# A depthwise convolution's taps between TensorE, VectorE and ScalarE: another split, another accumulator, another order

## Chip, cores, metric

The kernel runs on one core of a Trainium2 chip. The metric is the device time in microseconds, the median of several executions. Beside it there is one profiled execution of the same kernel, from which every row below comes.

## What is computed

The input x is one image of 192 channels and 128 x 128 points in float32. The reference, cut to what matters:

```python
# x: (1, 192, 128, 128)
xn  = layernorm over channels, twice, then * ln_w + ln_b
qkv = einsum('bchw,oc->bohw', xn, w_qkv)                  # 576 channels
qkv = depthwise 3x3 convolution of qkv with w_dw, padding SAME
q, k, v = split(qkv, 3); each times spatial_interaction
q, k = q / |q|, k / |k|                                   # norms over all 16384 points
attn = softmax(einsum('bhcn,bhdn->bhcd', q, k) * temperature)   # 8 heads of 24 channels
x = x + w_proj @ (attn @ v)
t = tokens(x)
t = t + top-2-of-4 expert FFN(layernorm(t))               # 192 -> 768 -> 192, gelu
```

## The kernel before

The kernel has two phases, one behind the other, each a block in which every engine runs its own stream of instructions, ordered against the others by semaphores alone. Only the first phase is touched by the change. It reads x, normalises it, computes qkv and the convolution of q and k, and sums the 192 x 192 products of q and k and their squares. (The convolution of v, the attention output and the experts come in the second phase.)

The first phase walks over the image in NB = 32 steps of ROWS = 4 image rows, 512 points. It is a software pipeline: in step i the engines work on several tiles at once, and each engine's `step(i)` is the list of what it issues, in order.

- For tile b = i + 2: TensorE transposes x to token-major (`tp` banks), ScalarE copies it into `xtok` (L542, L544), VectorE takes moments (`bn_stats`, L650, and `bn_aggr`, L666), GpSimd computes `rs_all`, the inverse standard deviation, by seven operations on 128x4 elements, two of them powers (L439 to L446).
- For tile a = i + 1: ScalarE normalises xtok into `tn` with four activations (L569), one for each row, with scale `rs_all` and bias `nb`. nb = -mean * rs_all is one VectorE operation on 128x4 elements (L658). A fifth activation doubles the last 64 channels (L573, semaphore tn_dup).
- For tile i: TensorE transposes tn back to channel-major, ScalarE and VectorE split the result into a rounded part and a rest (`xh_a`, `xl_a`, `x_c`; VectorE's two subtractions are L638 and L640, semaphore lo_ok). TensorE computes z = w_qkv @ x in five groups of output channels, `z(i, 0)` to `z(i, 4)`, through the two banks `zb`; ScalarE copies z 0 to 2 (q and k, 384 channels, three groups ct of 128) into the window `zwin[i % 2]` (L479), and z 3 and 4 into `zv`, which is stored.
- For tile n = i - 1: the 3x3 convolution of the three groups ct, as nine shifted multiply-adds ("taps") of 128 partitions x 512 points. Taps 0 and 1 are TensorE products with a diagonal matrix (`dw(n, ct)`, L725) into one of two PSUM banks `db`. Taps 2 to 7 are VectorE scalar_tensor_tensor operations (L625), one chain for each ct: five read the bank and write it again, the last one reads the bank and writes `acc` in SBUF. Tap 8 is computed by ScalarE into `last_tap` (L495). GpSimd adds acc and last_tap (L422) and multiplies by the spatial factor into `qs` (L425, semaphore qs_ok): two 128x512 operations for each ct, six a step.
- For tile m = i - 2: ScalarE sums the squares of qs (`square`, L520); TensorE transposes qs (`q_tr`, L741), ScalarE copies the result (`copy_q`, L470), TensorE multiplies q by k (`gram`, L753).

The order on VectorE, in `step(i)`, before: five taps of (n, 0); the two subtractions; the last tap of ct 0; four taps of ct 1; the moments of b; five taps of ct 1 and ct 2; nb of a; tap (2, 3); the aggregates of b; taps (2, 4) and (2, 5). `tap(n, ct, k)` waits for the tap before it in its own chain through `dw_l[ct]`. On TensorE: the transposes of tn; dw(n, 1); q_tr 0; the transposes of x for b (they wait for lo_ok); q_tr 1; gram 0; dw(n, 2); then z 0 to z 3 with q_tr and gram between; dw(i, 0) for the next step; z 4. `dw` of a ct waits until the bank it writes is free: before, until the last tap of the chain that used the bank is done.

In a few steps near the start and the end (`PIECES_AT`) pieces of the experts' weights are split too: ScalarE rounds each (L582), GpSimd computes the rest (L458), and SP stores both; a piece's buffer is free when the store of an earlier one has landed.

Whole tiles have 512 points; the tile n = 0 has 384, and the tile n = 32, which holds the last image row alone, 128.

## Time and profile before

| | us |
|---|---|
| median of 3 runs | 2011.33 |
| lowest, highest | 2010.43, 2011.7 |
| time of the profiled execution | 2010.43 |
| its span in the trace | 2008.7 |

Over the whole span TensorE (PE) is busy for 1814.1 us (90%), VectorE (DVE) 1397.1 (70%), ScalarE (ACT) 1274.3 (63%), GpSimd (POOL) 1127.7 (56%). These shares mix phases with different limits. The first phase fills about 50 to 620 us, so a question about it has to be put to that stretch: the views below are each cut to a window of time. A row of a timeline gives start and length; consecutive equal instructions are drawn together, with their count. A row of a group gives count, busy time, mean duration of one, and the idle time ahead of them with what ended it. Lengths of neighbouring instructions of one engine overlap a little, so that the time an instruction costs in a row of others is the distance of starts, not its length.

### The profile page before, as it was taken

How to read it: one execution, taken by the hardware profiler on the slowest of the kernel's cores; microseconds unless marked ns; L12 is line 12 of the kernel's file. 1: busy time of each engine (PE TensorE's matmuls, PEld its weight loads, DVE VectorE, ACT ScalarE, POOL GpSimd, SP SyncE). 2: the span in 40 equal slices, each digit the busy share in tenths (PEclk: the TensorE clock that was granted, in tenths of full speed). 3: DMA queues.
4: the chain of work that ended last, by engine and by line, in shares of the span. 5: the costliest groups of instructions: out<-in, count | busy, mean ns of one | idle time of the engine just before them, and what ended most of it. 6: DMA issues, size and time to landing. Idle time of an engine off the chain costs nothing.

```text
span 2008.7 us, 35796 instructions
## 1 busy us (share of the span) xinstructions
PE 1814.1 (90%) x9716; PEld 1484.0 (74%) x9716; DVE 1397.1 (70%) x3410; ACT 1274.3 (63%) x2468; POOL 1127.7 (56%) x1083
## 2 busy tenths in 40 slices
PE   4799999999785999598999999999999999999955
PEld 3566666666554667488989989899899888888844
DVE  4799999999785457576676676776766755555532
ACT  3687777777673444275666666666667667667622
POOL 3666666666663003577666666767676666444320
PEclk9899999999896999799999999999999999999977
DMA  4453333233343788677878888888887887666569
GB/s 103 140 156 93 93 86 90 87 91 89 99 118 102 227 271 257 235 229 202 230 211 230 222 221 222 224 220 216 227 211 195 251 209 191 169 163 180 129 185 333
DMA packets 254467, 361.97 MB, mean 180 GB/s; under 512 B 27496, under 2 KB 184040, under 8 KB 254312
## 3 DMA queue, kind: packets, MB, share of 16 engines
q1 hardware_dynamic: 191656, 278.59, 46.5%
q0 software_dynamic: 50880, 60.59, 15.0%
q10 hardware_dynamic: 11776, 20.98, 3.0%
q8 instruction: 67, 1.10, 0.2%
q14 instruction: 88, 0.72, 0.1%
HBM read 222.76 MB, written 137.30 MB: 179 GB/s over the span
## 4 chain that ended last, share of the span: by engine, by line
PE 55%; DMA 4%; POOL 3%; DVE 3%; issue 2%; ACT 1%; SPq 1%; POOLq 0%; DVEq 0%; ACTq 0%
PE bank L1791 21%; PE bank L1807 14%; PE bank L1808 6%; PE bank L1774 6%; PE bank L1834 4%; PE bank L1826 3%; DMA xn<-acc_scratch 2%; POOL xs_scratch L1235 2%; POOL acc_scratch L1250 1%; DMA vc_scratch<-yo 1%; DMA xs<-xs_scratch 1%; PE bank L1856 0%; DMA acc_scratch<-yo,tix 0%; DVE hl L1745 0%; ACT L1301 0%
## 5 line engine op out<-in xcount | busy, mean ns | idle before, releaser
L1250 POOL DMA_INDIRECT acc_scratch<-yo,tix x268 | 438.6, 1636 | 305.1 <-DVE yo L1632 239.2
L1791 PE MATMUL bank<-x_all,w1b 128*128 128x512 f32 x2010 | 548.9, 402 | 1.0 <-ACT hf L1301 1.0
L1807 PE MATMUL bank<-w_hl,hh 128*128 x1608 | 495.4, 360 | 7.0 <-DVE hl L1745 6.1
L1301 ACT ACTIVATE hf<-bank,b_col 128x512 f32<-128x512 f32 x402 | 277.1, 689 | 335.0 <-PE bank L1791 334.9
L1745 DVE TENSOR_TENSOR hl<-hf,hh 128x512 fp32r<-128x512 f32 x402 | 277.3, 690 | 272.7 <-ACT hh L1304 272.5
L1808 PE MATMUL bank<-w_hl,hl 128*128 x1608 | 404.7, 252 | 0.0
L1791 PEld LDWEIGHTS bank<-x_all,w1b 128*128 128x128 f32 x2010 | 348.1, 188 | 55.2 <-ACT hf L1301 1.4
L625 DVE SCALAR_TENSOR_TENSOR bank<-zwin,wdw,bank 128x512 f32<-128x512 f32 (+2 forms) x495 | 360.6, 734 | 29.1 <-PE bank L725 19.3
L1807 PEld LDWEIGHTS bank<-w_hl,hh 128*128 128x128 f32 x1608 | 301.9, 188 | 41.4 <-issue 11.2
L1808 PEld LDWEIGHTS bank<-w_hl,hl 128*128 128x128 f32 x1608 | 306.0, 190 | 17.4
L1235 POOL DMA_INDIRECT xs_scratch<-xn,idx x256 | 261.9, 1023 | 85.0 <-issue 75.6
L1304 ACT ACTIVATE hh<-hf 128x512 fp32r<-128x512 f32 x402 | 254.0, 632 | 12.7
L422 POOL TENSOR_TENSOR last_tap<-acc,last_tap 128x512 f32<-128x512 f32 (+2 forms) x99 | 125.2, 1265 | 180.2 <-ACT last_tap L495 147.3
L725 PE MATMUL bank<-zwin,diag 128*128 128x512 f32 (+2 forms) x396 | 185.0, 591 | 8.0 <-POOL zwin L454 7.5
L1774 PE MATMUL bank<-x_all,w1b 120*96 120x512 f32 x381 | 122.5, 416 | 12.1 <-issue 9.0
L425 POOL TENSOR_TENSOR qs<-last_tap,s_bc 128x512 f32<-128x512 f32 (+2 forms) x99 | 123.5, 1248 | 7.8
L1627 DVE SCALAR_TENSOR_TENSOR yo<-bank,wt,b2w 128x192 f32<-128x192 f32 x268 | 104.4, 410 | 29.9 <-PE bank L1808 29.9
L1311 ACT ACTIVATE b2w<-b2b,wt 128x192 f32 x268 | 118.1, 440 | 0.0
L725 PEld LDWEIGHTS bank<-zwin,diag 128*128 128x128 f32 x396 | 71.3, 196 | 58.7 <-issue 53.1
L1632 DVE SCALAR_TENSOR_TENSOR yo<-bank,wt,yo 128x192 f32<-128x192 f32 x268 | 103.7, 407 | 0.0
L479 ACT ACTIVATE zwin<-bank,bz 128x512 f32<-128x512 f32 x96 | 66.2, 689 | 55.7 <-PE bank L767 55.7
L1256 POOL TENSOR_TENSOR rstd<-mv,pw 128x4 f32<-128x4 f32 x32 | 6.6, 207 | 166.2 <-DVE mv L1427 165.7
(260 smaller groups left out, 2988.0 us busy)
## 6 DMA issues: line engine op xcount, KB each, us to landing
w1b<-w1s_scratch SPq DMA_DIRECT2D x134, 768.0 KB, 5.2
xs<-xs_scratch SPq DMA_DIRECT2D x67, 522.0 KB, 6.1
xtok_scratch<-xtok SPq DMA_DIRECT2D x32, 384.0 KB, 2.7
v_scratch<-zv SPq DMA_DIRECT2D x64, 192.0 KB
vc_scratch<-yo ACTq DMA_DIRECT2D x64, 192.0 KB, 3.8
vd<-vc_scratch SPq DMA_DIRECT2D x64, 192.0 KB
xtok<-xtok_scratch SPq DMA_DIRECT2D x32, 384.0 KB, 7.1
acc_scratch<-x SPq DMA_DIRECT2D x32, 384.0 KB, 5.4
```

The source lines that it names most:

```text
L422: nc.gpsimd.tensor_tensor(last_tap[:, ct, lo:hi, :], acc[:, ct, lo:hi, :], last_tap[:, ct, lo:hi, :], ALU.add).then_inc(lt_p, 1)
L625: nc.vector.scalar_tensor_tensor(out=acc[:, ct, lo:hi, :] if last else bank, in0=zwin[n.par][:, ct, ky + lo:ky + hi, kx:kx + W], scalar=wd ...
L725: last = nc.tensor.matmul(db[(n.par + ct) % 2][:, lo * W:hi * W].rearrange("p (r w) -> p r w", w=W), diag[:, ct, k, :], zwin[n.par][:, ct, ...
L1235: nc.gpsimd.indirect_dma_start(xs_dram, bass.IndirectOffsetOnAxis(ap=idx[:, h, b * NT + t:b * NT + t + 1], axis=0), src, None).then_inc(st ...
L1250: nc.gpsimd.indirect_dma_start(acc_dram, bass.IndirectOffsetOnAxis(ap=tix[:, J % 4, t:t + 1], axis=0), yo[:, J % YN, t, :], None, compute_ ...
L1301: nc.scalar.activation(hf[:, k % 3, :], lb[k % 2][:, :], ACT.Gelu, bias=b1_col[:, bass.ds(exp_of[J] * CH + k, 1)]).then_inc(gelu, 1)
L1304: nc.scalar.activation(hh[:, k % 3, :], hf[:, k % 3, :], ACT.Copy).then_inc(hh_ok, 1)
L1745: nc.vector.tensor_tensor(hl[:, k % 3, :], hf[:, k % 3, :], hh[:, k % 3, :].bitcast(FP32), ALU.subtract).then_inc(hl_ok, 1)
L1774: last = nc.tensor.matmul(cb[u % 4][0:MV, :].rearrange("p (b w) -> p b w", w=W), w[:, kx, :], v[:, :, kx:kx + W], start=(n == 0), stop=(n ...
L1791: last = nc.tensor.matmul(lb[k % 2][:, :], w[:, q, :], v[:, J % 2, :], start=(i == 0), stop=(i == 4))
L1807: nc.tensor.matmul(yb[t][:, 0:2 * C], hh[:, k % 3, cols], w, start=(k == 0), stop=False, skip_group_check=True)
L1808: last = nc.tensor.matmul(yb[t][:, 0:C], hl[:, k % 3, cols], w[:, 0:C], start=False, stop=(k == CH - 1), skip_group_check=True)
```

## The change

The change does five things in the first phase.

1. Tap 2 of ct 0 moves from VectorE to TensorE (`PE_TAPS`, `DVE_TAPS`): TensorE has 3, 2, 2 taps, VectorE 5, 6, 6.
2. A VectorE chain accumulates in `acc`, in SBUF. Its first tap reads the PSUM bank and writes acc, the others read acc and write acc. Before, all but the last wrote the bank. The first tap waits for qs_ok of the tile before (which frees acc), which before only the last tap did.
3. The bank of `dw` is therefore free after the first tap of its chain, and TensorE waits for that one.
4. nb and its semaphore go. The normalisation of xtok into tn, four operations of 128x192, moves from ScalarE (activation with scale and bias) to VectorE (tensor_scalar: subtract the mean, multiply by rs_all).
5. The orders change. VectorE: three taps of ct 0 ahead of the subtractions (`HEAD_START`), then taps of ct 1 and ct 0 in turn, then of ct 1 and ct 2 in turn, the moments, tap (2, 3), the four normalisations, tap (2, 4), the aggregates, tap (2, 5). ScalarE: all three squares in a row before copy_q 0; the copies of z 0 to z 3 in a row behind copy_q 3 and act_tap 2. TensorE: dw(n, 0) at the head of step i instead of dw(i, 0) ahead of z 4 in the step before; gram 3 ahead of z 2.

```diff
--- before.py
+++ after.py
@@ -45,10 +45,10 @@
 GV = C // 2 // CV
 KV, MV = CV * (RV + 2), CV * RV
 
-PE_TAPS = [[0, 1], [0, 1], [0, 1]]
-DVE_TAPS = [[2, 3, 4, 5, 6, 7], [2, 3, 4, 5, 6, 7], [2, 3, 4, 5, 6, 7]]
+PE_TAPS = [[0, 1, 2], [0, 1], [0, 1]]
+DVE_TAPS = [[3, 4, 5, 6, 7], [2, 3, 4, 5, 6, 7], [2, 3, 4, 5, 6, 7]]
 POOL_TAP = 8
-HEAD_START = 5
+HEAD_START = 3
 CX = C + E
 CY = CX + E
 C3 = 3 * C + E
@@ -174,7 +174,6 @@
             stat = sb(p1, "stat", [128, 2, ROWS, 6])
             mv = sb(p1, "mv", [128, 2, ROWS, 2])
             small = sb(p1, "small", [128, 6, ROWS])
-            nb = sb(p1, "nb", [128, ROWS])
             gw = sb(p1, "gw", [128, 2, E])
             gwc = sb(p1, "gwc", [128, 2, E])
             wph = sb(p1, "wph", [128, 4, PIECE], F32R)
@@ -225,7 +224,7 @@
             bn_ok = sem("bn_ok")
             stats = sem("stats")
             r_link, r_ok = sem("r_link"), sem("r_ok")
-            nb_ok, tn_ok, tn_dup = sem("nb_ok"), sem("tn_ok"), sem("tn_dup")
+            tn_ok, tn_dup = sem("tn_ok"), sem("tn_dup")
             ac_t = sem("ac_t")
             hi_ok, lo_ok = sem("hi_ok"), sem("lo_ok")
             z_t, z_a = sem("z_t"), sem("z_a")
@@ -511,26 +510,21 @@
                         nc.scalar.activation(zwin[i.par][:, :, 0:2, 1:W + 1], zwin[1 - i.par][:, :, 4:6, 1:W + 1],
                                              ACT.Copy).then_inc(carry, 1)
                     n = i - 2
-
-                    def square(ct):
-                        if n.within(0, NB):
-                            lo, hi = slots(n)
+                    if n.within(0, NB):
+                        lo, hi = slots(n)
+                        for ct in range(QK):
                             act.wait_ge(qs_ok, QK * n.val + ct + 1)
                             wait(act, sq_ok, QK * n.val + ct)
                             nc.scalar.activation(junk[:, lo * W:hi * W], qs[:, n.par, ct, lo:hi, :].rearrange("p r w -> p (r w)"),
                                                  ACT.Square, accum_out=nrm[:, ct, bass.ds(n.val, 1)]).then_inc(sq_ok, 1)
-
-                    def row_q(t):
-                        if n.within(0, NB):
-                            copy_q(n, t)
-
-                    def tap(ct):
-                        if (i - 1).within(0, NB):
-                            act_tap(i - 1, ct)
-
-                    row_q(0)
-                    square(0)
-                    row_q(1)
+                        copy_q(n, 0)
+                    if (i - 1).within(0, NB):
+                        act.wait_ge(z_a, 5 * min(i.val, NB) if i.static else 5 * i.val)
+                        act_tap(i - 1, 0)
+                    if n.within(0, NB):
+                        copy_q(n, 1)
+                    if (i - 1).within(0, NB):
+                        act_tap(i - 1, 1)
                     b = i + 2
                     if b.within(0, NB - 1):
                         for k in (0, 1):
@@ -538,40 +532,22 @@
                             if k == 0:
                                 wait(act, st_xt[b.par], 16 * b.half)
                                 wait(act, tn_ok, b.val - 1)
-                                wait(act, bn_ok, b.val - 1)
                             nc.scalar.activation(xtok[:, b.par, 2 * k:2 * k + 2, 0:CA],
                                                  tp[k][:, 0:2 * CA].rearrange("p (r c) -> p r c", c=CA), ACT.Copy)
                             nc.scalar.activation(xtok[:, b.par, 2 * k:2 * k + 2, CA:C],
                                                  tp[k][:, 2 * CA:2 * C].rearrange("p (r c) -> p r c", c=CB),
                                                  ACT.Copy).then_inc(xt_a, 1)
+                    if n.within(0, NB):
+                        copy_q(n, 2)
+                        copy_q(n, 3)
                     if (i - 1).within(0, NB):
-                        act.wait_ge(z_a, 5 * min(i.val, NB) if i.static else 5 * i.val)
-                    tap(0)
+                        act_tap(i - 1, 2)
                     if i.within(0, NB - 1):
-                        copy_z(i, 0)
-                    row_q(2)
-                    square(1)
-                    if i.within(0, NB - 1):
-                        copy_z(i, 1)
-                    row_q(3)
-                    tap(1)
-                    if i.within(0, NB - 1):
-                        copy_z(i, 2)
-                    tap(2)
-                    if i.within(0, NB - 1):
-                        copy_z(i, 3)
-                    a = i + 1
-                    if a.within(0, NB - 1):
-                        act.wait_ge(nb_ok, a.val + 1)
-                        wait(act, ac_t, 2 * a.val)
-                        act.wait_ge(xt_a, 2 * a.val + 2)
-                        for t in range(ROWS):
-                            last = nc.scalar.activation(tn[:, t, 0:C], xtok[:, a.par, t, 0:C], ACT.Identity, bias=nb[:, t:t + 1],
-                                                        scale=rs_all[:, bass.ds(a.val * ROWS + t, 1)])
-                        last.then_inc(tn_ok, 1)
-                        act.wait_ge(tn_ok, a.val + 1)
+                        for ct in range(4):
+                            copy_z(i, ct)
+                    if (i + 1).within(0, NB - 1):
+                        act.wait_ge(tn_ok, (i + 1).val + 1)
                         nc.scalar.activation(tn[:, :, C:256], tn[:, :, CA:C], ACT.Copy).then_inc(tn_dup, 1)
-                    square(2)
                     if i.within(0, NB - 1):
                         copy_z(i, 4)
                     for n, g in pieces_of(i):
@@ -614,17 +590,17 @@
 
                     lo, hi = slots(n)
                     ky, kx = divmod(DVE_TAPS[ct][k], KX)
-                    bank = db[(n.par + ct) % 2][:, lo * W:hi * W].rearrange("p (r w) -> p r w", w=W)
+                    a = acc[:, ct, lo:hi, :]
                     if k == 0:
+                        wait(dve, qs_ok, QK * (n.val - 1) + ct + 1)
                         dve.wait_ge(dw_t, QK * n.val + ct + 1)
+                        before = db[(n.par + ct) % 2][:, lo * W:hi * W].rearrange("p (r w) -> p r w", w=W)
                     else:
                         dve.wait_ge(dw_l[ct], n_dve[ct] * n.val + k)
-                    last = k == n_dve[ct] - 1
-                    if last:
-                        wait(dve, qs_ok, QK * (n.val - 1) + ct + 1)
+                        before = a
                     nc.vector.scalar_tensor_tensor(
-                        out=acc[:, ct, lo:hi, :] if last else bank, in0=zwin[n.par][:, ct, ky + lo:ky + hi, kx:kx + W],
-                        scalar=wdw[:, ct, DVE_TAPS[ct][k]:DVE_TAPS[ct][k] + 1], in1=bank, op0=ALU.mult, op1=ALU.add).then_inc(dw_l[ct], 1)
+                        out=a, in0=zwin[n.par][:, ct, ky + lo:ky + hi, kx:kx + W],
+                        scalar=wdw[:, ct, DVE_TAPS[ct][k]:DVE_TAPS[ct][k] + 1], in1=before, op0=ALU.mult, op1=ALU.add).then_inc(dw_l[ct], 1)
 
                 def step(i):
                     n, a, b = i - 1, i + 1, i + 2
@@ -640,9 +616,13 @@
                         nc.vector.tensor_tensor(x_c[CB:128, 0, :], tp[1][CB:128, :], x_c[CB:128, 0, :].bitcast(FP32), ALU.subtract)\
                             .then_inc(lo_ok, 1)
                     if has_n:
-                        tap(n, 0, HEAD_START)
-                        for k in range(4):
+                        for k in range(n_dve[0] - HEAD_START):
                             tap(n, 1, k)
+                            tap(n, 0, k + HEAD_START)
+                        for k in range(n_dve[0] - HEAD_START, n_dve[1]):
+                            tap(n, 1, k)
+                            if k + 1 < n_dve[1]:
+                                tap(n, 2, k - (n_dve[0] - HEAD_START))
                     if b.within(0, NB - 1):
                         dve.wait_ge(xt_a, 2 * b.val + 2)
                         wait(dve, r_ok, 2 * b.val - 2)
@@ -650,15 +630,16 @@
                             last = nc.vector.bn_stats(stat[:, b.par, t, :], xtok[:, b.par, t, 0:C])
                         last.then_inc(bn_ok, 1)
                     if has_n:
-                        for ct, k in ((1, 4), (2, 0), (1, 5), (2, 1), (2, 2)):
-                            tap(n, ct, k)
+                        tap(n, 2, 3)
                     if a.within(0, NB - 1):
-                        wait(dve, tn_ok, a.val)
+                        wait(dve, ac_t, 2 * a.val)
                         dve.wait_ge(r_ok, 2 * a.val + 2)
-                        nc.vector.scalar_tensor_tensor(out=nb[:, :], in0=mv[:, a.par, :, 0], scalar=-1.0,
-                                                       in1=rs_all[:, bass.ds(a.val * ROWS, ROWS)], op0=ALU.mult, op1=ALU.mult).then_inc(nb_ok, 1)
+                        for t in range(ROWS):
+                            last = nc.vector.tensor_scalar(tn[:, t, 0:C], xtok[:, a.par, t, 0:C], mv[:, a.par, t, 0:1],
+                                                           rs_all[:, bass.ds(a.val * ROWS + t, 1)], ALU.subtract, ALU.mult)
+                        last.then_inc(tn_ok, 1)
                     if has_n:
-                        tap(n, 2, 3)
+                        tap(n, 2, 4)
                     if b.within(0, NB - 1):
                         dve.wait_ge(bn_ok, b.val + 1)
                         nc.vector.memset(pause[:, 0:1], 0.0)
@@ -666,7 +647,6 @@
                             last = nc.vector.bn_aggr(mv[:, b.par, t, :], stat[:, b.par, t, :])
                         last.then_inc(stats, 1)
                     if has_n:
-                        tap(n, 2, 4)
                         tap(n, 2, 5)
 
                 def setup():
@@ -719,7 +699,7 @@
 
                     if ct == 2 or not (n.static and n.val == 0):
                         last_n, last_ct = (n, 0) if ct == 2 else (n - 1, ct + 1)
-                        pe.wait_ge(dw_l[last_ct], n_dve[last_ct] * (last_n.val + 1))
+                        pe.wait_ge(dw_l[last_ct], n_dve[last_ct] * last_n.val + 1)
                     for k, tap in enumerate(PE_TAPS[ct]):
                         ky, kx = divmod(tap, KX)
                         last = nc.tensor.matmul(db[(n.par + ct) % 2][:, lo * W:hi * W].rearrange("p (r w) -> p r w", w=W),
@@ -770,6 +750,8 @@
                 def step(i):
                     n, m = i - 1, i - 2
                     has_i, has_n, has_m = i.within(0, NB - 1), n.within(0, NB), m.within(0, NB)
+                    if has_n:
+                        dw(n, 0)
                     if has_i:
                         pe.wait_ge(tn_dup, i.val + 1)
                         wait(pe, xt_a, 2 * min(i.val + 2, NB) if i.static else 2 * i.val + 4)
@@ -810,15 +792,10 @@
                     if has_m:
                         q_tr(m, 3)
                         gram(m, 2)
+                        gram(m, 3)
                     if has_i:
                         z(i, 2)
-                    if has_m:
-                        gram(m, 3)
-                    if has_i:
                         z(i, 3)
-                    if i.within(0, NB):
-                        dw(i, 0)
-                    if has_i:
                         z(i, 4)
 
                 def setup():
```

## Rows read from the trace of the kernel before

**Rows 1.** Windows: length, busy us of PE, PEld, DVE, ACT, POOL; clock, DMA, GB/s:
```profile
133.75:492.26 358.51, 329.02 (x1662) 224.82 (x1661) 349.49 (x632) 283.38 (x630) 225.30 (x274) 1.00 0.31 91
526.69:552.16 25.47, 15.63 (x69) 10.53 (x67) 15.75 (x32) 13.76 (x31) 14.70 (x17) 0.80 0.37 108
```

**Rows 2.** Groups, 133.75 to 492.26 us: count | busy us, mean ns | idle before:
```profile
L625 DVE SCALAR_TENSOR_TENSOR bank<-zwin,wdw,bank 128x512 f32<-128x512 f32 x316 | 235.0, 750 | 6.0
...
L666 DVE BATCH_NORM_AGGREGATE mv<-stat 128x2 f32<-128x6 f32 x84 | 7.7, 149 | 0.0
...
L725 PE MATMUL bank<-zwin,diag 128*128 128x512 f32 x252 | 119.1, 595 | 0.0
```

**Rows 3.** Timeline of VectorE in a steady step: start us, length us:
```profile
304.48 1.27 DVE L658 SCALAR_TENSOR_TENSOR nb<-mv,rs_all 128x4 f32<-128x4 f32 x1
305.68 0.74 DVE L625 SCALAR_TENSOR_TENSOR bank<-zwin,wdw,bank 128x512 f32<-128x512 f32 x1
...
308.14 3.92 DVE L625 SCALAR_TENSOR_TENSOR bank<-zwin,wdw,bank 128x512 f32<-128x512 f32 x5
311.96 0.68 DVE L638 TENSOR_TENSOR xl_a<-bank,xh_a 128x512 fp32r<-128x512 f32 x1
...
313.40 0.75 DVE L625 SCALAR_TENSOR_TENSOR acc<-zwin,wdw,bank 128x512 f32<-128x512 f32 x1
314.07 3.12 DVE L625 SCALAR_TENSOR_TENSOR bank<-zwin,wdw,bank 128x512 f32<-128x512 f32 x4
317.10 1.13 DVE L650 BATCH_NORM_STATS2 stat<-xtok 128x6 f32<-128x192 f32 x4
```

**Rows 4.** Timeline of GpSimd in the same step:
```profile
304.44 1.30 POOL L422 TENSOR_TENSOR last_tap<-acc,last_tap 128x512 f32<-128x512 f32 x1 [2.04 <-ACT last_tap L495]
305.81 1.28 POOL L425 TENSOR_TENSOR qs<-last_tap,s_bc 128x512 f32<-128x512 f32 x1
```

**Rows 5.** Line L658 (nb): duration min/median/max, first and last start:
```profile
L658 DVE SCALAR_TENSOR_TENSOR nb<-mv,rs_all x32: 145/1275/1293, 30.8 to 570.1; 128x4 f32<-128x4 f32 x32
```

**Rows 6.** Timeline of VectorE at 117 us:
```profile
117.00 0.15 DVE L658 SCALAR_TENSOR_TENSOR nb<-mv,rs_all 128x4 f32<-128x4 f32 x1
```

**Rows 7.** Timeline of GpSimd at 117 us:
```profile
117.05 1.30 POOL L422 TENSOR_TENSOR last_tap<-acc,last_tap 128x512 f32<-128x512 f32 x1 [2.10 <-ACT last_tap L495]
```

**Rows 8.** Timeline of GpSimd at 1039 us:
```profile
1039.41 0.22 POOL L1256 TENSOR_TENSOR rstd<-mv,pw 128x4 f32<-128x4 f32 x1
1039.70 1.38 POOL L1258 TENSOR_TENSOR rstd<-rstd,pw 128x4 f32<-128x4 f32 x1
```

**Rows 9.** Timeline of VectorE at 1039 us:
```profile
1039.45 0.72 DVE L1745 TENSOR_TENSOR hl<-hf,hh 128x512 fp32r<-128x512 f32 x1 [0.44 <-ACT hh L1304]
```

**Rows 10.** Single lines, whole span: duration ns min/median/max:
```profile
L1258 POOL TENSOR_TENSOR rstd<-rstd,pw x32: 1007/1040/1377, 702.5 to 1534.3; 128x4 f32<-128x4 f32 x32
...
L1745 DVE TENSOR_TENSOR hl<-hf,hh x402: 677/692/741, 852.8 to 1919.3; 128x512 fp32r<-128x512 f32 x134
...
L1529 DVE SCALAR_TENSOR_TENSOR rt<-msk,rt x8: 215/218/222, 779.9 to 1572.6; 128x64 f32<-128x64 f32 x8
```

**Rows 11.** Timeline of VectorE at 1010 us:
```profile
1010.41 1.37 DVE L1436 TENSOR_SCALAR xn<-x,mv,rstd 128x192 f32<-128x192 f32 x4
1011.70 0.16 DVE L1440 TENSOR_TENSOR sraw<-x,rstd 128x16 f32<-128x16 f32 x1
```

**Rows 12.** Waits, 200 to 450 us: total us, times, longest us:
```profile
PE bank L794 <- DVE x_c L640: 15.8, 14, 1.2
```

**Rows 13.** Groups of the first phase:
```profile
L625 DVE SCALAR_TENSOR_TENSOR acc<-zwin,wdw,bank 128x512 f32<-128x512 f32 x93 | 69.3, 745 | 3.1
...
L458 POOL TENSOR_TENSOR wpl<-stage,wph 128x384 fp32r<-128x384 f32 x16 | 15.7, 1003 | 7.5 <-ACT wph L582 6.9
```

**Rows 14.** Windows of 6 us with TensorE partly idle:
```profile
578.00:584.00 6.00, 3.53 (x17) 2.31 (x17) 4.90 (x7) 4.21 (x9) 5.79 (x6) 1.00 0.32 95
786.00:792.00 6.00, 4.76 (x14) 3.32 (x15) 3.67 (x10) 1.09 (x2) 4.56 (x5) 0.72 0.88 263
```

## The prediction

> **What bounds the kernel now.** The change touches only the first phase, the loop over 32 steps that fills roughly 50 to 620 us of the span, so I read that stretch alone. First the windows view [rows 1]: from 133.75 to 492.26 us, 21 steps long, the steps repeat every 17.07 us (358.51/21), VectorE is busy for 349.49 of 358.51 us (97.5%), TensorE for 329.02, ScalarE 283.38, GpSimd 225.30. The step from 526.69 us is another case: 25.47 us long, with VectorE busy for 15.75 of them; there a chain of stored weight pieces sets the time. Then VectorE's groups [rows 2] and the order inside one step [rows 3]. One step is 18 taps of the depthwise convolution, two subtractions of 128x512 (311.96 to 313.40, 1.44 us), four moments (about 1.05), four aggregates (7.7/21 = 0.37 [rows 2]), and the small operation nb. What is left for the 18 taps is 17.07 - 1.44 - 1.05 - 0.37 - 1.20 = 13.0 us, 0.72 each: a tap that follows one of its own chain starts 0.79 us after it (5 taps in 3.92 us), one that follows another chain 0.67 us after it (313.40 to 314.07).
>
> The striking row is nb. It works on 128x4 elements, and takes a median of 1275 ns where its minimum is 145 [rows 5]. In every one of the 21 steady steps it begins some 0.04 us behind a GpSimd 128x512 operation and ends with it: 304.48 + 1.27 against 304.44 + 1.30 [rows 3, 4]. At 117.00 us it begins 0.05 us ahead of one and takes 0.15 [rows 6, 7]. nb has two inputs in SBUF. The taps, whose second input is a PSUM bank, run at a mean of 750 ns beside the same GpSimd work [rows 2]. So in this trace a VectorE operation with two SBUF inputs waits until a running GpSimd operation is over, and one with a single SBUF input does not. The other direction shows at 1039.70 us: a GpSimd operation of usually 1040 ns takes 1.38 us where VectorE's hl (two SBUF inputs) holds from 1039.45 to 1040.17 [rows 8 to 10]. Neither direction shows a cost of handing over. The small GpSimd operations hold VectorE by almost nothing: hl beside the 128x4 one at 1039.41 takes 0.72 us, where its median is 0.69.
>
> **The change part by part.**
>
> 1. *nb goes, four normalisations come to VectorE.* Off: the slot of nb, 304.48 to 305.68, 1.20 us. On: four 128x192 tensor_scalar. The same form later in the kernel takes 1.29 us for four (1010.41 to the next start at 1011.70) [rows 11]. With one tensor input they should not be held by GpSimd. From ScalarE four operations of some 0.5 us go; it has 3.6 us of slack a step, so that is worth nothing by itself. A slot of 0.32 us for 192 columns lies between 218 ns for 64 and 692 for 512 [rows 10], so it runs at the same pace per column as these.
>
> "VectorE: DVE Perf Modes" of the Trainium skill, section on the perf-mode tier table, lists tensor_scalar on fp32 in SBUF at twice the rate of tensor_tensor. By that the four would take about half a microsecond less (an estimate from the page), and the step 19.6 us; the row does not bear it out.
>
> 2. *One tap of ct 0 moves to TensorE.* VectorE has 17 taps. Interleaving the chains leaves two dependent pitches (0.79) and 15 at 0.67: 11.6 us. TensorE gets two more passes (252 in 21 steps of 6 taps [rows 2] are two a tap), about 0.33 us apart, 0.66 us. TensorE is busy 15.67 us of 17.07 (329.02/21 [rows 1]), so its step would be 16.3, with the idle before the xc transposes (1.1 to 1.2 us, waiting for VectorE's x_c [rows 12]) as its cover. If VectorE were not the slower, TensorE would be, at 16.3.
>
> 3. *The taps accumulate in SBUF.* 14 of the 17 taps (all but k = 0) now read zwin and acc, both in SBUF. By themselves they should cost no more: hl, same columns, two SBUF inputs, is 692 ns. The trace has no such tap at 512 columns; bounds are 692 from below and 750, the tap with a bank [rows 2], from above. The sum of VectorE's own work is 11.6 + 1.44 + 1.05 + 0.37 + 1.29 = 15.8 us, 1.3 less than now. But each of the 14 now meets GpSimd: six operations of 1.29 us a step, 7.7 us [rows 4]. Now they run beside the taps at no cost.
>
> Walking a step, with strict turns between a waiting GpSimd operation and the next tap, t = 0 where tap (ct 0, k 0) starts: GpSimd's add for ct 2 starts at 0.1 beside tap (0,0), and holds (0,1) from 0.8 to 1.4: 0.6 lost. Its multiply follows one tap later and holds (0,2): 1.3 lost. The two subtractions read a bank and pass (4.1 to 5.5). Four taps and (1,2) bring t to 8.9; the add for ct 0 then runs beside (2,0), which reads a bank, and holds (1,3): 0.6 lost. Its multiply holds (2,1): 1.3 lost. The add for ct 1 runs beside the moments (0.3 lost), its multiply beside the four normalisations (nothing lost). Together 4.1, and 0.2 for the seven small ones: the step becomes 15.8 + 4.3 = 20.1 us. Bounds: all the single-input work (three k = 0 taps, subtractions, moments, normalisations, aggregates: 6.2 us) covering GpSimd gives 15.8 + 7.7 - 6.2 = 17.3; no cover gives 15.8 + 7.7 + 0.2 = 23.7.
>
> 4. *Order and waits.* A bank is free after its first tap, not its last; the taps at k = 0 wait for qs of the step before instead. By the walk GpSimd has finished these (3.4 us into the step for ct 2, needed at 8.9). dw(n,0) goes ahead of the transposes of TensorE, in the idle time it now gets: after z 4 it would sit some 1.3 us for tn and some 2.7 for x_c. ScalarE's order puts the copies of z 0 to z 3 behind copy_q 3, which may hold z 2 for about a microsecond, inside the same idle time. The square of ct 2 waits for GpSimd with everything behind it on ScalarE, until 3.4 us into the step; act_tap 0 behind it is needed at 8.2. I cost these at nothing as long as the step is 20 us; if the hold-ups were gone, item 2's 16.3 is the floor.
>
> **The sum.** 31 full steps (93 whole last taps into acc, three a step [rows 13]), of which two are set by the weight pieces, with over 9 us in which VectorE idles ([rows 1] has one of them): 29 x (20.1 - 17.1) = 87. Four of the steps with weight pieces add four GpSimd operations of 1.0 us or more each [rows 13]; half of that I take as hidden: 8. Together +95 on the profiled execution's 2010.4 us, itself 0.9 under the median of three: 2105 us.
>
> **Rivals.**
> - *Taps win over GpSimd when back to back*: a GpSimd operation then gets in only beside a single-input one; lost time is 0.6 + 0.6 + 0.6 + 0.3, the step 17.9, the time 2010 + 29 x 0.8 + 8 = about 2042. No row shows three operations contending.
> - *GpSimd is late, so little is covered*: towards 23.7 a step, 2010 + 29 x 6.6 + 8 = 2210. For it: GpSimd's chain of seven small operations each waits for a tap (up to 0.7), which moves its large ones away from the covering work.
> - *TensorE's clock falls in the new idle time*: from 786 to 792 us TensorE was busy for 4.76 of 6 us and the granted clock was 0.72; from 578 to 584 it was busy for 3.53 and stayed at 1.00 [rows 14]. By TensorE's steady order dw(n,2) ends about 2.8 us after x_c; at the lower level I take 4 to 4.5, and tap (2,0) waits about 1.2 us: +35, 2140.
> - *Faster: the hold is short*. If a two-input tap of 512 columns shares with GpSimd, or only the start of the GpSimd operation holds, the step falls to TensorE's 16.3: 2010 - 29 x 0.8 = 1988. It decides where less than 1.3 us a step is lost out of GpSimd's 7.7. Against it: nb was held for 1.27 of 1.30 us, 21 times in 21.
> - *Two-input taps run at half rate.* 14 x 0.53 = 7.4 us more: 27 to 28 a step, about 2320. Against it: a scalar_tensor_tensor of 128x64 with two SBUF inputs takes 218 ns [rows 10]; 692 for 512 columns and 218 for 64 lie on one line of 1.06 ns a column and 150 fixed, which leaves no room for a doubled column time at 64.
>
> The half rate is what "Vector Engine (DVE) Microarchitecture Reference" of the Trainium skill, section Points that are easy to get wrong, says of a scalar_tensor_tensor with two non-bf16 SBUF sources; the trace's 128x64 row speaks against it.
>
> **How the numbers follow.** Turns as walked, with or without the clock: 0.62 (own range 2070 to 2150). Taps first: 0.12. GpSimd late: 0.15. Half rate: 0.04. Short hold: 0.07, of which 0.02 comes out within 0.2% and 0.05 faster. A difference of under 0.2% (4 us) can't be told from none here. The range leaves out the half rate, the short hold and the far ends of the two cases beside the walk: 2040 to 2200. Slower 0.93.
>
> **What would show it.** In the changed profile I look for a steady step of about 20 us; taps with acc as input whose mean is well over 750 ns (a part of them 1.3 to 2), taps from a bank still at 750; GpSimd's 128x512 operations over 1.29 us in part; the four normalisations near 1.3 us; TensorE busy 16.3 us of 20 with its idle in front of tn and xc transposes. Taps of acc all at 690 to 750 would make the forecast wrong towards 1988; all at 1.2 us or more wherever GpSimd is idle, wrong towards 2320.

## The result: slower by 5.0%, 2110.4 us

| | before | after |
|---|---|---|
| median, 4 runs each, us | 2010.88 | 2110.36 |
| lowest, highest | 2003.6, 2011.7 | 2107.52, 2113.6 |
| profiled execution, its span | 2010.43, 2008.7 | 2107.51, 2105.4 |
| steady step of the first phase | 17.07 | 19.86 |

The ratio is 1.0504, 95% interval 1.0483 to 1.0524. I forecast 2105 with a range of 2040 to 2200. Below, a "step" is the distance between two starts of VectorE's second subtraction (L616 here, L640 before), averaged over 17 to 21 steady steps.

The windows view of the changed kernel over 18 steady steps, columns as in [rows 1]:

```profile
139.92:497.40 357.48, 310.69 (x1458) 206.13 (x1458) 342.76 (x576) 215.25 (x470) 231.55 (x235) 0.99 0.27 78
```

VectorE is still busy for 96% of the stretch, with one tap a step fewer. Its groups and GpSimd's over the same stretch show what fills it; they answer to [rows 2, 4]:

```profile
L601 DVE SCALAR_TENSOR_TENSOR acc<-zwin,wdw,acc 128x512 f32<-128x512 f32 x252 | 224.4, 929 | 1.3
L601 DVE SCALAR_TENSOR_TENSOR acc<-zwin,wdw,bank 128x512 f32<-128x512 f32 x54 | 40.3, 747 | 12.9 <-PE bank L705 12.3
L638 DVE TENSOR_SCALAR tn<-xtok,mv,rs_all 128x192 f32<-128x192 f32 x72 | 39.9, 613 | 0.0
...
L424 POOL TENSOR_TENSOR qs<-last_tap,s_bc 128x512 f32<-128x512 f32 x54 | 85.5, 1583 | 4.2
L421 POOL TENSOR_TENSOR last_tap<-acc,last_tap 128x512 f32<-128x512 f32 x54 | 71.3, 1321 | 111.4 <-DVE acc L601 90.6 <-ACT last_tap L494 13.9 <-POOL rs_all L445 6.9
```

The taps that read a bank still take 747 ns, those that read acc 929, and the normalisations 613 where the same form took about 375 later in the kernel. GpSimd's multiply went from 1.28 to 1.58 us. An ordinary step on VectorE's timeline, against [rows 3] (the next second subtraction is at 358.62):

```profile
338.77 0.69 DVE L616 TENSOR_TENSOR x_c<-bank,x_c 64x512 fp32r<-64x512 f32 x1
339.49 0.75 DVE L601 SCALAR_TENSOR_TENSOR acc<-zwin,wdw,bank 128x512 f32<-128x512 f32 x1
340.16 2.73 DVE L601 SCALAR_TENSOR_TENSOR acc<-zwin,wdw,acc 128x512 f32<-128x512 f32 x4
342.84 0.75 DVE L601 SCALAR_TENSOR_TENSOR acc<-zwin,wdw,bank 128x512 f32<-128x512 f32 x1
343.51 5.07 DVE L601 SCALAR_TENSOR_TENSOR acc<-zwin,wdw,acc 128x512 f32<-128x512 f32 x5
348.50 1.12 DVE L630 BATCH_NORM_STATS2 stat<-xtok 128x6 f32<-128x192 f32 x4
349.55 1.04 DVE L601 SCALAR_TENSOR_TENSOR acc<-zwin,wdw,acc 128x512 f32<-128x512 f32 x1
350.51 2.21 DVE L638 TENSOR_SCALAR tn<-xtok,mv,rs_all 128x192 f32<-128x192 f32 x4
...
354.25 0.73 DVE L601 SCALAR_TENSOR_TENSOR acc<-zwin,wdw,bank 128x512 f32<-128x512 f32 x1
355.02 2.97 DVE L601 SCALAR_TENSOR_TENSOR acc<-zwin,wdw,acc 128x512 f32<-128x512 f32 x2
357.91 0.68 DVE L614 TENSOR_TENSOR xl_a<-bank,xh_a 128x512 fp32r<-128x512 f32 x1
```

And GpSimd's at the same place:

```profile
340.21 1.56 POOL L443 TENSOR_TENSOR small<-small,pw 128x4 f32<-128x4 f32 x1
...
343.05 1.30 POOL L421 TENSOR_TENSOR last_tap<-acc,last_tap 128x512 f32<-128x512 f32 x1 [0.76 <-POOL rs_all L445]
344.43 1.61 POOL L424 TENSOR_TENSOR qs<-last_tap,s_bc 128x512 f32<-128x512 f32 x1
348.74 1.30 POOL L421 TENSOR_TENSOR last_tap<-acc,last_tap 128x512 f32<-128x512 f32 x1 [2.70 <-DVE acc L601]
350.12 1.62 POOL L424 TENSOR_TENSOR qs<-last_tap,s_bc 128x512 f32<-128x512 f32 x1
354.48 1.28 POOL L421 TENSOR_TENSOR last_tap<-acc,last_tap 128x512 f32<-128x512 f32 x1 [2.74 <-DVE acc L601]
355.84 1.60 POOL L424 TENSOR_TENSOR qs<-last_tap,s_bc 128x512 f32<-128x512 f32 x1
```

Read them side by side. Where GpSimd has only small operations, four taps on acc take 2.73 us, 0.67 each. Beside an add and a multiply five of them take 5.07, about 1.7 more, and two take 2.97, about 1.4 more. The normalisations begin at 350.51 and the first ends behind GpSimd's multiply, at 351.86. GpSimd waits in its turn: 1.6 instead of 1.28 is the rest of the tap that was running. VectorE is never idle in this step of 19.85 us.

Not every step is like this one. In three of the 18 steps VectorE also waits for TensorE, and they take 20.6 us:

```profile
304.26 0.75 DVE L601 SCALAR_TENSOR_TENSOR acc<-zwin,wdw,bank 128x512 f32<-128x512 f32 x1 [1.62 <-PE bank L705]
315.67 0.75 DVE L601 SCALAR_TENSOR_TENSOR acc<-zwin,wdw,bank 128x512 f32<-128x512 f32 x1 [1.26 <-PE bank L705]
```

In each of the three TensorE's granted clock is 0.92 over the step. The other 15 have a clock of 1.00 and take 19.6 to 19.9 us; in 12 of these VectorE waits for 0.2 us or less. Whether the new order by itself costs anything these rows do not show, and the experiments had to part the two.

### The profile page after: what moved, and what is told of

The parts are those of the page before. It is cut to its first block, busy times and chain, and to the rows that moved or that the text cites. A ratio compares the mean times of both kernels' runs of the same rounds, so it can differ in the third digit from the quotient of the medians.

```text
span 2105.4 us, 35846 instructions
## 1 busy us (share of the span) xinstructions
PE 1864.8 (89%) x9782; PEld 1506.2 (72%) x9782; DVE 1484.8 (71%) x3474; ACT 1224.5 (58%) x2340; POOL 1196.4 (57%) x1083
## 4 chain that ended last, share of the span: by engine, by line
PE 53%; DMA 4%; POOL 3%; DVE 2%; issue 2%; ACT 1%; SPq 0%; POOLq 0%; ACTq 0%; DVEq 0%
PE bank L1768 20%; PE bank L1784 14%; PE bank L1785 6%; PE bank L1751 6%; PE bank L1811 4%; PE bank L1803 3%; DMA xn<-acc_scratch 3%; POOL xs_scratch L1212 2%; POOL acc_scratch L1227 1%; DMA vc_scratch<-yo 1%; PE bank L1833 0%; DMA acc_scratch<-yo,tix 0%; DVE hl L1722 0%; ACT L1278 0%; DVE stat L1397 0%
## 5 line engine op out<-in xcount | busy, mean ns | idle before, releaser
L601 DVE SCALAR_TENSOR_TENSOR acc<-zwin,wdw,acc 128x512 f32<-128x512 f32 (+2 forms) x462 | 401.5, 909 | 2.6
L421 POOL TENSOR_TENSOR last_tap<-acc,last_tap 128x512 f32<-128x512 f32 (+2 forms) x99 | 131.2, 1325 | 211.9 <-DVE acc L601 179.0
L705 PE MATMUL bank<-zwin,diag 128*128 128x512 f32 (+2 forms) x462 | 218.0, 602 | 10.5 <-issue 10.5
L424 POOL TENSOR_TENSOR qs<-last_tap,s_bc 128x512 f32<-128x512 f32 (+2 forms) x99 | 149.2, 1508 | 7.8
L705 PEld LDWEIGHTS bank<-zwin,diag 128*128 128x128 f32 x462 | 86.1, 201 | 78.8 <-issue 74.3
L469 ACT ACTIVATE qk_tok<-bank 128x384 f32<-128x384 f32 x128 | 62.2, 486 | 118.8 <-PE bank L721 118.1
L601 DVE SCALAR_TENSOR_TENSOR acc<-zwin,wdw,bank 128x512 f32<-128x512 f32 (+2 forms) x99 | 72.2, 730 | 46.3 <-PE bank L705 45.2
```

The source lines that it names most:

```text
L424: nc.gpsimd.tensor_tensor(qs[:, n.par, ct, lo:hi, :], last_tap[:, ct, lo:hi, :], s_bc[:, n.par, lo:hi, :], ALU.mult).then_inc(qs_ok, 1)
L601: nc.vector.scalar_tensor_tensor(out=a, in0=zwin[n.par][:, ct, ky + lo:ky + hi, kx:kx + W], scalar=wdw[:, ct, DVE_TAPS[ct][k]:DVE_TAPS[ct] ...
L705: last = nc.tensor.matmul(db[(n.par + ct) % 2][:, lo * W:hi * W].rearrange("p (r w) -> p r w", w=W), diag[:, ct, k, :], zwin[n.par][:, ct, ...
```

## The experiments

Each kernel is one of the two with the edit shown (a_ of the kernel after, b_ of the one before); a number after a name is the steady step in us. "Ratio" is to the kernel before on the same chip; four runs of each edited kernel, six of the last two.

**1. The accumulator alone, both ways.** `a_bank` is the changed kernel with the accumulator put back:

```diff
-                    a = acc[:, ct, lo:hi, :]
+                    before = db[(n.par + ct) % 2][:, lo * W:hi * W]...
+                    a = before        # and acc for the last k; qs_ok is waited for there
-                        pe.wait_ge(dw_l[last_ct], n_dve[last_ct] * last_n.val + 1)
+                        pe.wait_ge(dw_l[last_ct], n_dve[last_ct] * (last_n.val + 1))
```

> The kernel after the change, with only the accumulator put back: the taps write the PSUM bank again and only the last one of a chain writes acc; split of taps, order and the normalisation on VectorE stay. Theory (VectorE operations with two SBUF inputs wait for GpSimd's 128x512 operations): the taps fall to a mean of about 750 ns, GpSimd's multiply to 1.28 us; of the 3.6 us a step that are lost to such waits in the changed kernel only the 0.9 us of the normalisations stay; step about 17.2 us, time about 2035 (2020 to 2050). Rival (the new order and the waits on TensorE cost it): the step stays over 19 us, time over 2085.

`b_sbuf` is the kernel before with the same lines the other way round.

> The kernel before, with only the accumulator changed: the first tap of a chain reads the bank, all write acc in SBUF, and the bank is free after the first tap. Theory: 15 of 18 taps can now be held by GpSimd; mean of the taps that read acc 900 ns or more, step 19.5 to 21 us, time 2085 to 2130. Rival (the accumulator costs nothing, order does): 2005 to 2015.

Measured: a_bank 2104.3 us (20.04), ratio 1.0467 (1.0446 to 1.0487). b_sbuf 2105.4 us (19.95), ratio 1.0492 (1.0466 to 1.0517). The second came as my theory had it, the first as the rival had it. VectorE's groups in the steady steps, first of a_bank:

```profile
L602 DVE SCALAR_TENSOR_TENSOR bank<-zwin,wdw,bank 128x512 f32<-128x512 f32 x238 | 169.3, 750 | 59.6 <-PE bank L706 57.9
```

then of b_sbuf:

```profile
L625 DVE SCALAR_TENSOR_TENSOR acc<-zwin,wdw,acc 128x512 f32<-128x512 f32 x270 | 258.0, 961 | 6.3
```

In a_bank the taps are at 750 again, GpSimd's two at 1.28, and VectorE idles for 59.6 us in 17 steps, 3.5 a step. All that the hold of the taps gave back was lost waiting for TensorE, at a granted clock of 1.00. In b_sbuf the accumulator alone costs 2.9 us a step; its clock is 0.93, but in 18 steps VectorE waits only 5.7 us for TensorE. So the change has two costs of nearly the same length, which don't add: GpSimd's hold, and the new order. I had named the first and priced the second at nothing.

**2. The normalisation alone, both ways.** `b_tn` is the kernel before with nb and the four activations replaced by the change's four tensor_scalar; `a_nb` is the changed kernel with nb and the activations.

```diff
-                        nc.vector.scalar_tensor_tensor(out=nb[:, :], in0=mv[:, a.par, :, 0], scalar=-1.0, ...
+                            last = nc.vector.tensor_scalar(tn[:, t, 0:C], xtok[:, a.par, t, 0:C], mv[...], rs_all[...], ...
```

> The kernel before, with only the normalisation moved: nb goes, four tensor_scalar of 128x192 stand in its place on VectorE, ScalarE keeps only the doubling. Theory A (a tensor_scalar with one SBUF tensor and two column operands is held by GpSimd too, as the trace after shows): the first of the four waits up to 1.3 us, slot 2.2 to 2.5 us against 1.20 of nb; time 2030 to 2050. Theory B (the prediction's: it isn't held): slot 1.3 us, time 2008 to 2018.

> The kernel after the change, with only the normalisation put back on ScalarE and nb on VectorE. Theory: VectorE's slot of 2.1 us for the normalisations becomes 0.15 to 1.4 us for nb, so 0.8 to 1.9 us a step less, 2055 to 2090, unless ScalarE's 2.1 us more in front of TensorE's transposes takes them back. Rival (the accumulator's waits are all of it, they only move): 2100 to 2115.

Measured: b_tn 2055.5 us (18.75), ratio 1.0233 (1.0216 to 1.0250), more than even theory A gave; a_nb 2096.1 us (19.34), ratio 1.0435 (1.0417 to 1.0452), between the theory's range and the rival's. The timelines of b_tn, VectorE and then GpSimd:

```profile
310.50 3.31 DVE L652 TENSOR_SCALAR tn<-xtok,mv,rs_all 128x192 f32<-128x192 f32 x4
```

```profile
310.46 1.29 POOL L422 TENSOR_TENSOR last_tap<-acc,last_tap 128x512 f32<-128x512 f32 x1 [2.05 <-ACT last_tap L495]
311.84 1.27 POOL L425 TENSOR_TENSOR qs<-last_tap,s_bc 128x512 f32<-128x512 f32 x1
```

A tensor_scalar with one tensor input in SBUF and two column operands is held as well, in this step about 2 us over the 1.2 us that four take when free. In the next step the multiply is over when the four start, and they take 1.24; the mean of one is 642 ns. My prediction's item 1 had it that it is not held.

**3. The order.** `a_dw` puts dw(i, 0) back ahead of z 4 in the changed kernel, `a_bank_dw` in a_bank, `a_short_dw` in the changed kernel with GpSimd's two operations cut from 128x512 to 128x4. `b_dw` is the kernel before with dw(n, 0) at the head of the step.

```diff
-                    if has_n:
-                        dw(n, 0)
...
+                    if i.within(0, NB):
+                        dw(i, 0)
                         z(i, 4)
```

> The kernel after the change, with the accumulator back in the banks and dw(i, 0) back ahead of z 4 on TensorE. Theory (two bounds of nearly the same length in the changed kernel: GpSimd's hold of VectorE, and a chain TensorE dw(n, 0), three taps, two subtractions, transposes of x, z 0 to z 4; each alone gives 20 us a step): with both gone the step is 17.3 to 18.2 us, 2030 to 2055. Rival (what keeps the bank version at 20.0 us is something else in the order, ScalarE's copies of z in a row for one): 2080 to 2105.

> The kernel after the change, with only dw(i, 0) put back ahead of z 4. Theory of two bounds: the chain through TensorE goes, GpSimd's hold stays: VectorE 15.5 us of its own and 3.6 held, a step of 19.1 to 19.5 us, VectorE's idle in front of tap (0, 0) gone, 2080 to 2098. Rival (the order is the cause and the hold only fills idle time): 2030 to 2055.

> As the one with dw(i, 0) put back, and GpSimd's add and multiply work on one column of each row of the tile instead of 128 (this leaves most of qs out of the computation; the number of operations and all waits stay). Theory: no VectorE operation is held for over 0.1 us, taps with acc as input at 745 ns or less, the four normalisations in a slot of 1.2 us; step 16.5 to 17.8 us, 2010 to 2045. Rival (two inputs in SBUF cost of themselves): the taps stay over 850 ns.

> The kernel before, with only dw(n, 0) moved to the head of TensorE's step. Theory: it joins TensorE, five taps of ct 0 and the subtractions into one chain: 1.7 for dw, 3.9 for five taps, 1.4 for the subtractions, 10.5 to 11 from there to the end of z 4: 17.6 to 18.2 us a step, 2025 to 2045. Rival (TensorE has the idle time for it, as the prediction said): 2005 to 2013.

Measured: a_bank_dw 2091.8 us (19.33), ratio 1.0433 (1.0415 to 1.0450). a_dw 2111.9 us (19.82), 1.0542 (1.0520 to 1.0565). a_short_dw 2080.7 us (19.34), 1.0375 (1.0358 to 1.0392). b_dw 2052.9 us (18.60), 1.0229 (1.0207 to 1.0250). The place of dw alone costs the kernel before 1.5 us a step, more than I expected, but half of that comes with the clock. Here are two steps of b_dw:

```profile
312.38 3.92 DVE L625 SCALAR_TENSOR_TENSOR bank<-zwin,wdw,bank 128x512 f32<-128x512 f32 x5 [3.52 <-PE bank L725]
...
330.21 3.92 DVE L625 SCALAR_TENSOR_TENSOR bank<-zwin,wdw,bank 128x512 f32<-128x512 f32 x5 [0.68 <-PE bank L725]
```

The first belongs to the eight of 18 steps whose granted clock is 0.91 (0.57 from 299 to 303 us); they take 19.5 us. The others, at 1.00, take 17.85, which is 0.8 over the kernel before and what I expected. Put back in the changed kernel, dw brings nothing: a_dw lies above both of its ranges and a_short_dw above its range; a_bank_dw came as the rival had it. The chain I had drawn was not the only one. With GpSimd's work nearly gone VectorE is free, and the step is still 19.3. VectorE's groups of a_short_dw (19 steps):

```profile
L603 DVE SCALAR_TENSOR_TENSOR acc<-zwin,wdw,acc 128x512 f32<-128x512 f32 x266 | 186.8, 744 | 1.3
L603 DVE SCALAR_TENSOR_TENSOR acc<-zwin,wdw,bank 128x512 f32<-128x512 f32 x57 | 42.6, 748 | 69.2 <-PE bank L707 68.6
L640 DVE TENSOR_SCALAR tn<-xtok,mv,rs_all 128x192 f32<-128x192 f32 x76 | 23.6, 374 | 0.0
```

This settles the size of the hold: the same taps on acc take 744 ns without GpSimd, 929 with it, the normalisations 374 and 613 (this kernel leaves most of qs out of the computation). VectorE is busy 295.54/19 = 15.55 us a step here and 342.76/18 = 19.04 in the changed kernel, so 3.5 us a step are held on average. And it shows the other bound, on TensorE's timeline:

```profile
307.67 0.55 PE L723 MATMUL bank<-ident,qs 128*128 128x128 f32 x3 [1.69 <-ACT qk_tok L471]
...
314.25 0.58 PE L735 MATMUL bank<-qk_tok 128*96 128x96 f32 x4 [0.24 <-ACT qk_tok L471]
315.43 0.49 PE L749 MATMUL bank<-xh_a,wq_ah 128*128 128x512 f32 x1 [0.61 <-ACT zwin L480]
```

and on ScalarE's:

```profile
303.96 0.85 ACT L512 ACTIVATE zwin<-zwin 128x768 f32<-128x768 f32 x1
304.70 0.64 ACT L520 ACTIVATE xl_a<-qs 128x512 fp32r<-128x512 f32 x1
...
307.14 0.47 ACT L471 ACTIVATE qk_tok<-bank 128x384 f32<-128x384 f32 x1
```

The transpose q_tr 1 needs the bank that copy_q 0 empties, and copy_q 0 now stands behind three squares: from 304.70 to 307.14, 2.4 us. TensorE waits 1.69, then 0.24 and 0.61 for copies in a row: 2.5 of 19.3 us, and it is busy for the other 16.8.

**4. ScalarE's order put back.** `a_bank_dw_act` is a_bank_dw with ScalarE's list as in b_tn (one square between copies of q, copies of z between them); `a_dw_act` is the same on a_dw.

```diff
-                        for ct in range(QK):        # three squares
-                        copy_q(n, 0)
+                    row_q(0)
+                    square(0)
+                    row_q(1)
```

> The kernel after the change, with the accumulator in the banks, dw(i, 0) ahead of z 4, and ScalarE's order put back (one square between copies of q, copies of z between them). Of the change there stay the split of taps, VectorE's order and the normalisation on VectorE. Theory (TensorE waits at q_tr 1 for copy_q 0, which stands behind three squares on ScalarE, and at gram 3 and z 2 for copies): those 2.5 us a step go, step 17.0 to 18.2 us, 2015 to 2045. Rival (the moved tap or VectorE's order keeps it at 19.3 us): over 2075.

> The same, but with the accumulator in SBUF as in the changed kernel. Theory: GpSimd's hold alone is then the bound, 15.5 us of VectorE's own work and 3.6 held or more: step 19.0 to 20.0 us, 2085 to 2110, although nothing else waits any more. Rival (the hold fills only what the order leaves idle): within 10 us of the run above.

Measured: a_bank_dw_act 2063.7 us (18.46), ratio 1.0282 (1.0262 to 1.0301), outside both expectations. a_dw_act 2111.3 us (20.15), 1.0521 (1.0501 to 1.0542), a little over the theory's range. Between the two lies only the accumulator: 47.6 us, 1.7 us a step. So the rival by which the hold only fills idle time is out. Part of the 1.7 comes with the clock: seven of a_dw_act's 17 steps have a granted clock of 0.92 and take 20.4 to 20.9 us, the ten at 1.00 take 19.7 to 19.9, 1.2 to 1.4 over the other kernel. The 18.46 that stays still has held normalisations (679 ns) and its own wait, on TensorE's timeline of a_bank_dw_act:

```profile
305.17 1.99 PE L722 MATMUL bank<-zwin,diag 128*128 128x512 f32 x4 [1.14 <-DVE acc L618]
```

dw(n, 2) waits for the last tap of ct 0, since a chain that lives in the bank keeps it, and VectorE's new order finishes that chain four taps behind the subtractions, the old one finished it one tap behind them. So the change's orders fit a bank that is free after one tap; the accumulator in SBUF is what frees it, and what brings the hold.

**5. A version that is faster.** `b_nbp` is the kernel before with nb taken off VectorE: GpSimd computes it behind rs_all. `b_nbp17` moves tap 2 of ct 0 to TensorE as well.

```diff
+                        nc.gpsimd.tensor_tensor(small[:, 4, :], mv[:, b.par, :, 0], neg[:, :], ALU.mult)
+                        nc.gpsimd.tensor_tensor(small[:, 5, :], small[:, 4, :], t[1], ALU.mult)
+                        nc.gpsimd.tensor_tensor(nb[:, b.par, :], small[:, 5, :], t[2], ALU.mult).then_inc(nb_ok, 1)
-                        nc.vector.scalar_tensor_tensor(out=nb[:, :], ...
```

> The kernel before, with nb computed by GpSimd in three 128x4 operations behind rs_all, a step earlier; VectorE keeps everything else. Theory: VectorE loses the slot of 1.20 us in which it stood held, its step is 15.9 us, and TensorE's chain is next at about 16.2: 29 x 0.9 less, 1978 to 1992. Rival (TensorE, ScalarE and VectorE are so tied that the time is only moved): 2000 to 2010.

> As before with nb on GpSimd, and tap 2 of ct 0 on TensorE (four taps of ct 0 ahead of the subtractions). Theory: VectorE falls to 15.2 us a step, TensorE rises to 16.3 and is the bound: 16.3 to 16.8, so no better than the run above, 1985 to 2003. Rival (VectorE is still what ends the step): 1965 to 1980.

Measured: b_nbp 1998.5 us (16.71), ratio 0.9956 (0.9943 to 0.9969); b_nbp17 1998.3 us (16.77), 0.9957 (0.9944 to 0.9971). Both are faster than the kernel before by 9 us (0.4%), and not told apart. For b_nbp that is less than expected, for b_nbp17 it is as expected. In b_nbp, over 21 steps:

```profile
141.25:492.05 350.80, 328.62 (x1659) 224.87 (x1659) 327.82 (x609) 283.30 (x631) 238.13 (x337) 1.00 0.32 93
```

Of VectorE's 1.20 us only 0.37 were gained. TensorE and VectorE now wait for each other in turn (VectorE 0.57 us a step for dw, TensorE 0.78 for x_c), which is the likely reason; no run parts them. Moving a tap fills TensorE (342.31 of 352.21 us in b_nbp17) and gains nothing.

## Why the prediction was right

**The bound and the hold (what bounds the kernel now, item 3): right and shown.** VectorE bound the first phase, with TensorE's chain close behind: 1.20 us less on VectorE gained 0.37 (b_nbp). Of all the rows, the 128x4 operation held for 1.27 us was the one that told the sign. The Trainium skill has the rule in "SBUF — State Buffer", section "SBUF: two separate sides": a VectorE operation with two SBUF inputs and a GpSimd operation that reads SBUF exclude each other for the whole instruction. The runs agree for both sides: 744 against 929 ns, 1.28 against 1.58 us.

In one thing the trace differs: the power operation of 1.56 us at 340.21 does not hold the taps beside it, which take 2.73 for four; here the measurement decides.

**The turns: right.** GpSimd's 128x512 operations never took over 1.81 us, so each waited at most for the rest of one tap; the rival in which taps win over GpSimd falls. The rival in which GpSimd comes too late falls with the lost time, 4.3 us where it would need all 7.7.

**The half rate: out.** Unheld, a tap on acc takes 744 ns (a_short_dw), as one on a bank does.

**VectorE's own work: 15.8 forecast, 15.55 measured** (a_short_dw, the same VectorE list). **The lost time: 4.3 forecast, 4.3 measured** where nothing else interferes: six of the 18 steps have no idle time of VectorE, and take 19.85 us on average. The four adds and multiplies that the walk places beside taps do hold at its places: the add for ct 0 loses 0.65 us (0.6 forecast), its multiply 1.03 (1.3), the add for ct 2 0.55 (0.6), its multiply 0.90 (1.3), and behind the moments 0.30 are lost (0.3).

**Item 1 failed, and luck hid it.** The normalisations were said to pass under GpSimd's multiply, nothing lost. They lose 1.0 us there: the four take 2.21 us, and 1.25 in a_short_dw. The two multiplies, forecast 0.7 too high, made up for most of it. Over all 18 steps the lost time is 3.5 us and VectorE's idle time 0.8, so the mean step of 19.86 has other parts than the forecast's 20.1.

**Item 4 failed in its second half.** It costed the new order at nothing as long as the step is 20 us, and gave TensorE's 16.3 as the floor if the hold were gone. The first half stands: with dw and ScalarE's order put back (a_dw_act) the changed kernel is no faster. The second does not: where the taps are not held, the step is 19.3 to 20.0 us (a_short_dw, a_bank). (In a_bank dw also waits for the last tap of a chain; the change's own order with the accumulator in SBUF and GpSimd's operations short was not run.) The 16.3 counts TensorE's work, and b_nbp17, which moves the tap and keeps the order, has it (342.31/21), but not what its list waits for. With the accumulator in a bank I expected 2035 us, and the time is 2104. In the changed kernel TensorE is busy for 17.3 us a step (310.69/18), not 16.3.

**The sum: 87 + 8 forecast, 65 + 32 measured** (from the spans' difference of 96.7). The steady stretch has 23 steps that grew by 2.8 us each. The rest came from both ends of the phase, so that the total came within 5 us is partly luck. I had said that the two steps set by the weight pieces would hide the cost in their idle time; they grew from 26.3 to 32.8 and from 25.5 to 33.3 us. The runs show both costs there too: 30.8 and 30.9 us with the accumulator alone (b_sbuf), 31.6 and 29.9 with the taps in a bank (a_bank), 27.5 and 29.4 with GpSimd's operations short (a_short_dw). What each step waits for was not followed up.

**The clock: a ripple in the changed kernel, more in the experiments.** Windows of the changed kernel at 294, 300 and 306 us:

```profile
294.00:300.00 6.00, 4.26 (x21) 2.48 (x20) 5.63 (x8) 4.68 (x11) 5.16 (x8) 0.97 0.21 43
300.00:306.00 6.00, 6.00 (x27) 4.40 (x26) 4.38 (x7) 2.42 (x8) 4.44 (x4) 0.75 0.72 215
306.00:312.00 6.00, 5.15 (x29) 3.90 (x28) 6.00 (x12) 3.18 (x6) 2.92 (x2) 1.00 0.00 0
```

The clock was at its lower level for part of that step, which took 20.65 us instead of 19.6 to 19.9; over the 18 steps the clock's mean is 0.99, and the three such steps add some 0.15 us to the mean step. In b_dw and a_dw_act the same thing comes in nearly every second step, and there it is a part of what the edit costs.

## What to carry to other kernels

Look for a small VectorE operation that takes as long as a GpSimd one: it is held, and it tells beforehand what larger operations with the same inputs will pay. Keep an accumulator of VectorE in PSUM where GpSimd works at the same time, and work that GpSimd holds can be cheaper on GpSimd itself. When an order changes, follow every engine's list to what each entry waits for; the busy time of an engine is only a lower bound for a step that three engines share, and undoing one of two bounds of equal length leaves the time as it was, though the bound was real. Before reading one step of a timeline, compare its length and its clock with those of the other steps.

## What was not expected of the hardware

In this trace a tensor_scalar of 128x192 with one SBUF tensor and two column operands is held by GpSimd's 128x512 operations as a two-input operation is (374 ns free, 613 on average beside them, the first of four up to 1.45 us in the changed kernel), though free it takes 0.29 us of slot, no less than the four 128x192 moments (0.26). GpSimd's power operations on 128x4 are stretched too when VectorE runs two-input taps: 1.47 us on average against 1.01 for the second of them.
